# Weights of the two hidden layers prepared among the main steps, and batch-norm scalars by per-partition operands

## The chip, the cores and the metric

The kernel runs on one core of one Trainium2 chip. The metric is the time of one execution in device microseconds; 502.96 us is the median of three executions of the kernel before. The change is judged by the same number.

## The reference

A recommendation model for a batch of 512 with 39 categorical fields of 1000 values each and embeddings of 16 numbers. The part that fills most of the time is a first dense layer over 2 x 741 x 16 products of field pairs; behind it stand two hidden layers of 400 x 400 and one output row, each of the three 400-wide layers followed by a batch norm over the batch and a ReLU:

```python
p = proj[:, I_IDX] * v[:, J_IDX]                       # 741 pairs x 16, for xe and for x_sen
x_con = jnp.concatenate([_bilinear_all(xe, Wb1), _bilinear_all(x_sen, Wb2)], axis=1)
h = x_con
for w, b, g, be in ((mw0, mb0, g0, be0), (mw1, mb1, g1, be1), (mw2, mb2, g2, be2)):
    h = jax.nn.relu(_bn(h @ w.T + b, g, be))           # _bn: g * (h - mean) * rsqrt(var + EPS) + be
return h @ mw3.T + mb3
```

## The kernel before, in words

Every float32 product is done as three products of rounded parts: a value is split into a high part (a ScalarE copy to the rounded type) and a low part (VectorE: value minus high part), and TensorE computes high x high, high x low and low x high.

**Start.** 18 of the 39 fields are looked up with one-hot matmuls from a table held in SBUF (`table`, `select`, `x_rows`, `slot_bit`, `halves`), the rest with indirect DMAs of GpSimd.

**Main steps.** 52 steps (numbered 0 to 51, 26 for each of the two branches) run over tiles of 128 products. Step n takes 3 or 4 tiles (`TILES`): SyncE issues the weights of the step into `w_raw[n % 2]` and the operands into `opB` (L376, L387; L392 to L402 for the "diag" steps, which use `opA` and `opC`), VectorE makes the products (L826), ScalarE makes `w_hi` (L671) and `feat_hi` (L673), VectorE makes `w_lo` (L915) and `feat_lo` (L918), and TensorE multiplies (L1073 to L1075) into four sum banks. ScalarE's `w_hi` of step n waits until TensorE has finished step n-2, so it comes at the moment when TensorE goes over to step n-1. On VectorE the order in a step is product, `w_lo`, `feat_lo`. The order of the steps is walked by each engine in its own program; work that goes between steps (transposes, projections, the gate, DMAs of diag steps) is put there by hand: `beside(plan, after, ...)` enters it into the plan of one engine behind step `after`, and `walk` cuts the runs of equal steps at such a place. Runs of more than two steps are hardware loops.

**Tail.** Step 51 ends bank by bank; ScalarE copies each bank (L686), TensorE transposes the sums into four column banks (L1128), and keeps itself awake with 12 spare matmuls. Then come three batch norms and two hidden layers. Each layer has four column blocks c of 100 channels. For each block VectorE does bn_stats (L943) and bn_aggr (L946), ScalarE the square root of the variance (L694, `root`), VectorE five more small operations on 100 x 1 numbers (L955, L956, L960, L961, L962, `scale_and_shift`), then ScalarE applies scale, shift and ReLU twice: rounded into `feat_hi` (L705) and in full into `feat` (L709). GpSimd makes `feat_lo` of blocks 0 to 2 (L544), VectorE that of block 3 (L973). `link` is an operation after which VectorE waits for its completion before it goes on:

```python
link(dve.tensor_tensor(col(2), mean_var[:, c, 0:1], bias, ALU.add))
dve.tensor_tensor(col(3), bias, col(2), ALU.subtract).then_inc(dve_chain, 1)
chain[0] += 1
dve.wait_ge(root_ready, OC * layer + c + 1)
link(dve.reciprocal(col(0), col(0)))
link(dve.tensor_tensor(col(1), gain, col(0), ALU.mult))
dve.scalar_tensor_tensor(out=col(4), in0=col(3), scalar=col(1), in1=beta, op0=ALU.mult, op1=ALU.add)
```

TensorE does 48 matmuls of 512 columns for a hidden layer (L1159): k = 0 and 1 high parts for all four output blocks (16), their low parts (8), then six matmuls for each output block with k = 2 and 3. So output block 0 is complete after 30 matmuls, and each further one after six more. The last three small matmul groups (L1187) make the output row.

**Weights of the hidden layers, before.** They use the main steps' buffers as steps 52 and 53: SyncE issues 640 KB each (L507) when `w_lo` of step n-2 is done, ScalarE makes the high part (L681), the low part is made by VectorE for layer 0 (L936) and by GpSimd for layer 1 (L549); the two operations of layer 1 stand behind the activations of layer 0 in the programs of ScalarE and GpSimd.

Of the kernel before, what the change touches and what calls it, by code (L numbers as in the profile page):

```python
# [19 lines left out]
HIDDEN = 400  # L20
EPS = 1e-5
P = 128
BT = BATCH // P
# [5 lines left out]
OC = 4  # L29
CH = HIDDEN // OC  # L30
PICKED = 18
# [90 lines left out]


for n in diag_steps():
    if n > EARLY_STEPS:
        place_diag(n, 3 if STEPS[n % NSTEP][1] in (1, 3) else 2)
# [52 lines left out]
def build(nc, x_in, xt_in, emb_in, sen_w_in, sen_b_in, wb_in, w0_in, w12_in, w3_in, b3_in, affine_in, y_out):  # L179
# [15 lines left out]
    with ctx:  # L195
# [20 lines left out]
        zmax = sb("zmax", [P, BT * FIELDS])  # L216
        gate_t = sb("gate_t", [FIELDS, 3, BATCH])
        emb_t = sb("emb_t", [P, 2, BATCH])
# [9 lines left out]

        h0_b = opB[:, 0, :, 0:HIDDEN]

        x_raw = sb("x_raw", [P, BATCH], i32)
        x_digit = sb("x_digit", [P, BATCH], i32)
        x_rows = sb("x_rows", [P, BATCH], bf16)
        shift = sb("shift", [P, 1], i32)
# [10 lines left out]
        own = sb("own", [P, PICKED], bf16)  # L245
        select = sb("select", [P, PICKED, P], bf16)
        slot_bit = sb("slot_bit", [P, 3, TT // 2, BT, PICKED], i32)
        halves = sb("halves", [P, TT // 2 * BT, PICKED, CHANNELS])
        table = sb("table", [TR, PICKED, TT * CHANNELS])
        opC = sb("opC", [P, TMAX, BATCH])  # L250
        onehot = opC[0:TR, 0:LOOKUPS, :]
        stats = sb("stats", [CH, OC, 6])
        mean_var = sb("mean_var", [CH, OC, 2])
        norm = sb("norm", [CH, 5, OC])
        eps = sb("eps", [CH, 1])
        unused = sb("unused", [CH, 1])
        y_sb = sb("y_sb", [1, BATCH])

# [54 lines left out]
        feat_hi_ready = sem("feat_hi_ready")  # L313
        feat_lo_ready = sem("feat_lo_ready")
        w_hi_ready = sem("w_hi_ready")
        w_lo_ready = sem("w_lo_ready")
# [43 lines left out]
        def _(sp):  # L360
# [124 lines left out]
            diag_shifted(0, 1)  # L485
            for what, n0, count in walk(BESIDE_SP):
                if what != "run":
                    diag(n0, count)
                    continue
                br, m0 = divmod(n0, NSTEP)  # L490
# [23 lines left out]
        def _(pool):  # L514
# [38 lines left out]
        @block.scalar  # L553
        def _(act):
# [101 lines left out]
            act.wait_ge(const_in, 16 * 5)  # L656
            beside_steps = {"turn": turn, "project": project, "gate": gate}

# [17 lines left out]

            def hidden_weights(layer):
                n = NB * NSTEP + layer
                act.wait_ge(w_in[n % 2], 16 * (n // 2 + 1))
                act.wait_ge(step_done, n - 1)  # L680
                act.activation(w_hi[0:CH, n % 2, :, :], w_raw[0:CH, n % 2, :, :], ACT.Copy).then_inc(w_hi_ready, 1)  # L681

            hidden_weights(0)
            for t in range(BT):
                act.wait_ge(acc_done, t + 1)
                act.activation(h0_b[:, t, :], acc[t][:, 0:HIDDEN], ACT.Copy).then_inc(h0_copied, 1)  # L686
            for layer in range(3):
                src = bank[4:8] if layer % 2 == 0 else bank[0:4]

                def root(c):  # L690
                    act.wait_ge(var_ready, OC * layer + c + 1)
                    if layer >= 1:
                        act.wait_ge(norm_ready, OC * (layer - 1) + c + 1)
                    act.activation(norm[:, 0, c:c + 1], mean_var[:, c, 1:2], ACT.Sqrt, bias=eps[:, :]).then_inc(root_ready, 1)  # L694

                root(0)
                for c in range(OC):
                    if layer == 2 and c == 1:
                        root(1)
                    if layer == 2 and 1 <= c < OC - 1:  # L700
                        root(c + 1)
                    act.wait_ge(norm_ready, OC * layer + c + 1)
                    if layer < 2:

                        act.activation(feat_hi[0:CH, layer, c, :], src[c][0:CH, :], ACT.Relu,  # L705
                                       bias=norm[:, 4, c:c + 1], scale=norm[:, 1, c:c + 1]).then_inc(act_hi_ready, 1)
# [11 lines left out]
        def _(dve):  # L718
# [173 lines left out]
            early_low(2, 2)  # L892

            for what, *args in walk(BESIDE_DVE):
                if what != "run":
                    gate(*args)
                    continue
# [27 lines left out]
            def link(ins):  # L925
# [7 lines left out]

            n = NB * NSTEP
            dve.wait_ge(w_hi_ready, n + 1)
            dve.tensor_tensor(w_lo[0:CH, n % 2, :, :], w_raw[0:CH, n % 2, :, :],  # L936
                              w_hi[0:CH, n % 2, :, :].bitcast(fp32), ALU.subtract).then_inc(w_lo_ready, 1)
            for layer in range(3):
# [9 lines left out]
                def scale_and_shift(c):  # L948
# [15 lines left out]

# [13 lines left out]
        def _(pe):  # L978
# [176 lines left out]
            for layer in range(2):  # L1155
# [5 lines left out]

                pe.wait_ge(w_lo_ready, NB * NSTEP + layer + 1)
                for k in range(OC // 2):
                    pe.wait_ge(act_hi_ready, OC * layer + k + 1)
                    for c in range(OC):
                        product(k, c, w_hi, feat_hi, start=(k == 0))
                        product(k, c, w_lo, feat_hi)
                for k in range(OC // 2):
                    pe.wait_ge(act_lo_ready, (OC - 1) * layer + k + 1)
                    for c in range(OC):  # L1170
                        product(k, c, w_hi, feat_lo)
                for c in range(OC):
                    for k in range(OC // 2, OC):
                        if c == 0:
                            pe.wait_ge(act_hi_ready, OC * layer + k + 1)
                        product(k, c, w_hi, feat_hi)
                        product(k, c, w_lo, feat_hi)
                    for k in range(OC // 2, OC):
                        if c == 0 and k < OC - 1:
                            pe.wait_ge(act_lo_ready, (OC - 1) * layer + k + 1)  # L1180
                        elif c == 0:
                            pe.wait_ge(last_lo_ready, layer + 1)
                        last = product(k, c, w_hi, feat_lo, stop=(k == OC - 1))
                    last.then_inc(h_ready, 1)
# [70 lines left out]
```

## Time and profile before

| what | value |
|---|---|
| median of three executions | 502.96 us (502.63 to 503.43) |
| the profiled execution, its own time | 502.16 us |
| span from first to last instruction in it | 500.3 us |
| main steps end, TensorE | about 462.5 us |
| first batch norm and hidden layer 0, until TensorE starts layer 1 | 463.4 to 480.4 us |
| hidden layer 1 and the last batch norm, until the output is stored | 480.4 to 500.3 us |

The start times in the rows are microseconds from the start of the span. The profiled execution's own time is 1.86 us more than its span, for what lies before the first and behind the last instruction. "Idle before" in square brackets is the time in which the engine had nothing running just before the row's instruction, and what released it.

### The profile page before, as it was taken

The numbers are of one execution on the slowest core, as the hardware profiler recorded it, in microseconds if no ns is written. First come the engines' busy times: TensorE is split into PE (matmuls) and PEld (weight loads), VectorE is DVE, ScalarE is ACT, GpSimd is POOL, SyncE is SP. The second block draws the span as 40 slices with busy tenths as digits, with TensorE's granted clock in tenths as the row PEclk, the third lists the DMA queues.
The fourth block names the chain that finished last, engine by engine and source line by source line (L and its number), as shares of the span: only waits on it lengthen the run. The fifth ranks groups of instructions, "written<-read, shape, count | busy, mean of one in ns | idle before, by whom it ended". The sixth has DMA issues, their size and how long they took to land.

```text
span 500.3 us, 6647 instructions
## 1 busy us (share of the span) xinstructions
PE 484.1 (97%) x2612; PEld 457.5 (91%) x2612; DVE 351.0 (70%) x323; ACT 214.0 (43%) x203; POOL 123.6 (25%) x103
## 2 busy tenths in 40 slices
PE   8999679999999999999999999999999999999887
PEld 5889679999999999999999999999999999999653
DVE  6778386847777875767658776667778867671785
ACT  5854334324444543434453525244444333432653
POOL 6788788888810000000000000000000000000350
PEclk9999889999999999999999999999999999999989
DMA  8378976345486455236899482424854633321000
GB/s 208 95 233 229 308 234 224 105 140 159 130 253 201 174 166 161 86 130 238 286 314 311 135 296 88 141 83 133 262 178 173 205 123 118 143 71 33 0 1 1
DMA packets 36296, 82.12 MB, mean 164 GB/s; under 512 B 6044, under 2 KB 9638, under 8 KB 36271
## 3 DMA queue, kind: packets, MB, share of 16 engines
q1 hardware_dynamic: 29839, 74.07, 46.9%
q10 hardware_dynamic: 3744, 7.01, 3.9%
q0 software_dynamic: 2688, 0.69, 1.4%
q8 instruction: 17, 0.28, 0.2%
q14 instruction: 8, 0.07, 0.0%
HBM read 70.68 MB, written 6.88 MB: 155 GB/s over the span
## 4 chain that ended last, share of the span: by engine, by line
PE 82%; DVE 7%; SPq 4%; DMA 3%; ACT 2%; issue 1%; ACTq 0%
PE looked L1073 13%; PE looked L1074 12%; PE looked L1075 12%; PE distance L1073 12%; PE distance L1075 12%; PE distance L1074 12%; DMA opC<-blocks 2%; DMA w_raw<-in_w 2%; PE looked L1159 1%; DVE halves L790 1%; PE looked L1004 1%; PE tail L1159 1%; DVE stats L943 1%; DVE feat_lo L918 1%; DVE norm L955 1%
## 5 line engine op out<-in xcount | busy, mean ns | idle before, releaser
L915 DVE TENSOR_TENSOR w_lo<-w_raw,w_hi 128x1600 fp32r<-128x1600 f32 (+2 forms) x49 | 80.6, 1646 | 98.6 <-ACT w_hi L671 98.6
L1073 PE MATMUL looked<-w_hi,feat_hi 128*128 128x400 f32 (+1 forms) x364 | 128.6, 353 | 8.0 <-DVE feat_lo L918 4.4
L671 ACT ACTIVATE w_hi<-w_raw 128x1600 fp32r<-128x1600 f32 (+2 forms) x48 | 67.0, 1396 | 161.5 <-PE distance L1075 150.5
L1074 PE MATMUL looked<-w_lo,feat_hi 128*128 128x400 f32 (+1 forms) x364 | 126.1, 346 | 0.0
L1075 PE MATMUL looked<-w_hi,feat_lo 128*128 128x400 f32 (+1 forms) x364 | 126.0, 346 | 0.0
L1073 PE MATMUL distance<-w_hi,feat_hi 128*128 128x400 f32 (+1 forms) x364 | 125.5, 345 | 0.0
L1075 PE MATMUL distance<-w_hi,feat_lo 128*128 128x400 f32 (+1 forms) x364 | 125.3, 344 | 0.0
L1074 PE MATMUL distance<-w_lo,feat_hi 128*128 128x400 f32 (+1 forms) x364 | 124.8, 343 | 0.0
L536 POOL DMA_INDIRECT rows_b<-in_emb,table_row x84 | 110.2, 1312 | 25.6 <-issue 25.3
L918 DVE TENSOR_TENSOR feat_lo<-feat,feat_hi 128x2048 fp32r<-128x2048 f32 (+2 forms) x49 | 101.1, 2064 | 1.2 <-ACT feat_hi L673 1.0
L544 POOL TENSOR_TENSOR feat_lo<-feat,feat_hi 100x512 fp32r<-100x512 f32 x6 | 7.7, 1285 | 334.8 <-ACT feat L709 334.8
L826 DVE TENSOR_TENSOR feat<-proj_t,opB 128x2048 f32<-128x2048 f32 (+1 forms) x40 | 82.8, 2071 | 4.1 <-DMA opB<-blocks 4.1
L673 ACT ACTIVATE feat_hi<-feat 128x2048 fp32r<-128x2048 f32 (+2 forms) x48 | 82.3, 1715 | 5.3 <-DVE feat L826 5.3
L1073 PEld LDWEIGHTS looked<-w_hi,feat_hi 128*128 128x128 f32 (+1 forms) x364 | 68.8, 189 | 13.2 <-issue 8.7
L1074 PEld LDWEIGHTS looked<-w_lo,feat_hi 128*128 128x128 f32 (+1 forms) x364 | 68.9, 189 | 0.7 <-issue 0.7
L1075 PEld LDWEIGHTS looked<-w_hi,feat_lo 128*128 128x128 f32 (+1 forms) x364 | 69.0, 189 | 0.0
L1073 PEld LDWEIGHTS distance<-w_hi,feat_hi 128*128 128x128 f32 (+1 forms) x364 | 68.9, 189 | 0.0
L1074 PEld LDWEIGHTS distance<-w_lo,feat_hi 128*128 128x128 f32 (+1 forms) x364 | 68.7, 189 | 0.0
L1075 PEld LDWEIGHTS distance<-w_hi,feat_lo 128*128 128x128 f32 (+1 forms) x364 | 68.5, 188 | 0.0
L826 DVE TENSOR_TENSOR feat<-opA,opC 128x2048 f32<-128x2048 f32 (+2 forms) x9 | 17.9, 1991 | 4.8 <-DMA opC<-blocks 4.8
L574 ACT ACTIVATE proj_t<-looked 128x512 f32<-128x512 f32 (+1 forms) x9 | 5.4, 596 | 29.1 <-PE looked L1004 29.1
L1041 PEld LDWEIGHTS looked<-table,opC 125*128 125x128 f32 x128 | 16.8, 191 | 1.1 <-issue 0.3
(148 smaller groups left out, 308.5 us busy)
## 6 DMA issues: line engine op xcount, KB each, us to landing
w_raw<-in_w SPq DMA_DIRECT2D x30, 800.0 KB
w_raw<-in_w SPq DMA_DIRECT2D x20, 600.0 KB
opB<-blocks SPq DMA_DIRECT2D x30, 256.0 KB, 4.5
opC<-blocks SPq DMA_DIRECT2D x7, 768.0 KB, 7.5
opB<-blocks SPq DMA_DIRECT2D x9, 512.0 KB, 5.7
blocks<-emb_t ACTq DMA_DIRECT2D x7, 512.0 KB, 4.1
opB<-blocks SPq DMA_DIRECT2D x2, 1024.0 KB, 9.6
blocks<-proj_t ACTq DMA_DIRECT2D x7, 256.0 KB, 3.8
```

The source lines that it names most:

```text
L536: pool.indirect_dma_start(rows_b[:, t, CHANNELS * (f - BLOCK_PICKED):CHANNELS * (f - BLOCK_PICKED + 1)], None, emb_in, bass.IndirectOffset ...
L544: pool.tensor_tensor(feat_lo[0:CH, layer, c, :], feat[0:CH, layer, c, :], feat_hi[0:CH, layer, c, :].bitcast(fp32), ALU.subtract).then_inc ...
L671: act.activation(w_hi[0:R, s, 0:T, :], w_raw[0:R, s, 0:T, :], ACT.Copy).then_inc(w_hi_ready, 1)
L673: act.activation(feat_hi[0:R, s, 0:T, :], feat[0:R, s, 0:T, :], ACT.Copy).then_inc(feat_hi_ready, 1)
L826: dve.tensor_tensor(dst, a, b, ALU.mult).then_inc(feat_ready, 1)
L915: dve.tensor_tensor(w_lo[0:R, s, 0:T, :], w_raw[0:R, s, 0:T, :], w_hi[0:R, s, 0:T, :].bitcast(fp32), ALU.subtract).then_inc(w_lo_ready, 1)
L918: dve.tensor_tensor(feat_lo[0:R, s, 0:T, :], feat[0:R, s, 0:T, :], feat_hi[0:R, s, 0:T, :].bitcast(fp32), ALU.subtract).then_inc(feat_lo_r ...
L1041: last = pe.matmul(out, onehot[:, f % LOOKUPS, b * P:(b + 1) * P], table[:, f, :].rearrange("p (t e) -> p t e", t=TT), start=True, stop=True)
L1073: pe.matmul(out, hi, w_hi[0:R, s, q, :], start=start, stop=False)
L1074: pe.matmul(out, hi, w_lo[0:R, s, q, :], start=False, stop=False)
L1075: last = pe.matmul(out, lo, w_hi[0:R, s, q, :], start=False, stop=False)
L1159: return pe.matmul(dst[c][0:CH, :], weights[0:CH, layer, k, c * CH:(c + 1) * CH], inputs[0:CH, layer, k, :], start=start, stop=stop)
```

## The change

The weights of both hidden layers get buffers of their own: one DMA of 1.28 MB brings them into a part of `halves` behind main step 31, ScalarE makes their high parts behind steps 33 and 35, VectorE their low parts behind steps 34 and 36. To make room, buffers of the start (`x_raw`, `x_rows`, `select`, `x_digit`, `slot_bit`, `table`) and `y_sb` become views of `opB`, `gate_all` and `proj_t`. In `scale_and_shift` the two-tensor operations become `tensor_scalar` operations, which take one 100 x 1 input tensor and 100 x 1 columns as per-partition scalars; there are still five operations, with two `link`s where there were three. The matmuls are the same, with `mlp_hi` and `mlp_lo` in place of `w_hi` and `w_lo`.

```diff
+MLP_AFTER = 31
+for layer in range(2):
+    beside(BESIDE_ACT, MLP_AFTER + 2 + 2 * layer, "mlp", layer)
+    beside(BESIDE_DVE, MLP_AFTER + 3 + 2 * layer, "mlp", layer)
+beside(BESIDE_SP, MLP_AFTER, "mlp")
...
+        mlp_hi = sb("mlp_hi", [P, 2, OC, HIDDEN], fp32r)
+        mlp_lo = sb("mlp_lo", [P, 2, OC, HIDDEN], fp32r)
...
+        x_raw = opB[:, 1, 3, :].bitcast(i32)
+        x_rows = flat(opB[:, 1, :, :])[:, 5 * BATCH // 2:3 * BATCH].bitcast(bf16)
+        select = flat(opB[:, 1, :, :])[:, 0:PICKED * P // 2].bitcast(bf16).rearrange("p (f x) -> p f x", f=PICKED)
+        x_digit = gate_all[:, 0, :].bitcast(i32)
+        y_sb = gate_all[0:1, 0, :]
...
+        mlp_raw = halves[:, BT:TT // 2 * BT, :, :].rearrange("p x f e -> p (x f e)")[:, 0:2 * OC * HIDDEN].rearrange(
+            "p (l k o) -> p l k o", l=2, k=OC)
...
+            def mlp():
+                sp.wait_ge(halved, 3 * len(GROUPS))
+                sp.dma_start(mlp_raw[0:CH, :, :, :].rearrange("p l k o -> p (l k) o"), w12_in).then_inc(mlp_in, 16)
...
-            for layer in range(2):
-                n = NB * NSTEP + layer
-                sp.wait_ge(w_lo_ready, n - 1)
-                sp.dma_start(w_raw[0:CH, n % 2, :, :], w12_in[:, OC * layer:OC * (layer + 1), :]).then_inc(w_in[n % 2], 16)
...
-                if layer == 0:
-                    n = NB * NSTEP + 1
-                    pool.wait_ge(w_hi_ready, n + 1)
-                    pool.tensor_tensor(w_lo[0:CH, n % 2, :, :], w_raw[0:CH, n % 2, :, :],
-                                       w_hi[0:CH, n % 2, :, :].bitcast(fp32), ALU.subtract).then_inc(w_lo_ready, 1)
...
+            def mlp(layer):
+                act.wait_ge(mlp_in, 16)
+                act.activation(mlp_hi[0:CH, layer, :, :], mlp_raw[0:CH, layer, :, :], ACT.Copy).then_inc(mlp_hi_ready, 1)
...
-            hidden_weights(0)
...
-                if layer == 0:
-                    hidden_weights(1)
...
+            def mlp(layer):
+                dve.wait_ge(mlp_hi_ready, layer + 1)
+                dve.tensor_tensor(mlp_lo[0:CH, layer, :, :], mlp_raw[0:CH, layer, :, :],
+                                  mlp_hi[0:CH, layer, :, :].bitcast(fp32), ALU.subtract).then_inc(mlp_lo_ready, 1)
...
-                    link(dve.tensor_tensor(col(2), mean_var[:, c, 0:1], bias, ALU.add))
-                    dve.tensor_tensor(col(3), bias, col(2), ALU.subtract).then_inc(dve_chain, 1)
+                    dve.tensor_scalar(col(2), mean_var[:, c, 0:1], bias, bias, ALU.add, ALU.subtract).then_inc(dve_chain, 1)
                     chain[0] += 1
-
                     dve.wait_ge(root_ready, OC * layer + c + 1)
                     link(dve.reciprocal(col(0), col(0)))
-                    link(dve.tensor_tensor(col(1), gain, col(0), ALU.mult))
-                    dve.scalar_tensor_tensor(out=col(4), in0=col(3), scalar=col(1), in1=beta, op0=ALU.mult,
-                                             op1=ALU.add).then_inc(norm_ready, 1)
+                    dve.tensor_scalar(col(1), col(0), gain, None, ALU.mult).then_inc(dve_chain, 1)
+                    chain[0] += 1
+                    link(dve.tensor_scalar(col(3), col(0), gain, -1.0, ALU.mult, ALU.mult))
+                    dve.tensor_scalar(col(4), col(2), col(3), beta, ALU.mult, ALU.add).then_inc(norm_ready, 1)
```

## Rows read from the trace of the kernel before

**Rows 1.** Windows: busy us (instructions) of PE, PEld, DVE, ACT, POOL; granted clock; DMA share; GB/s.

```profile
100.00:462.00 362.00, 361.80 (x1981) 355.03 (x1980) 252.48 (x140) 144.71 (x109) 32.33 (x25) 1.00 0.53 170
480.40:492.00 11.60, 11.55 (x43) 8.10 (x44) 8.64 (x30) 6.96 (x13) 3.85 (x3) 0.85 0.01 2
```

**Rows 2.** Timeline of SyncE's queue around steps 29 to 31: start, us, what was issued.

```profile
262.76 7.08 SPq L376 DMA_DIRECT2D w_raw<-in_w  x2
279.12 0.38 SPq L387 DMA_DIRECT2D opB<-blocks  x1
```

**Rows 3.** Timeline of ScalarE: high parts of the weights of steps 29, 34 and 38.

```profile
275.27 1.54 ACT L671 ACTIVATE w_hi<-w_raw 128x1600 fp32r<-128x1600 f32 x1 [5.86 <-DMA w_raw<-in_w]
...
317.85 1.21 ACT L671 ACTIVATE w_hi<-w_raw 128x1200 fp32r<-128x1200 f32 x1 [5.44 <-PE distance L1075]
...
346.10 1.21 ACT L671 ACTIVATE w_hi<-w_raw 128x1200 fp32r<-128x1200 f32 x1 [3.94 <-PE distance L1075]
```

**Rows 4.** Timeline of VectorE: low parts of steps 35 and 37.

```profile
327.76 1.41 DVE L915 TENSOR_TENSOR w_lo<-w_raw,w_hi 128x1200 fp32r<-128x1200 f32 x1 [3.87 <-ACT w_hi L671]
...
340.81 1.41 DVE L915 TENSOR_TENSOR w_lo<-w_raw,w_hi 128x1200 fp32r<-128x1200 f32 x1 [1.72 <-ACT w_hi L671]
342.19 1.76 DVE L918 TENSOR_TENSOR feat_lo<-feat,feat_hi 128x1536 fp32r<-128x1536 f32 x1
```

**Rows 5.** Timeline of all engines: batch norm in front of hidden layer 0, blocks 1 and 2.

```profile
465.23 0.69 DVE L943 BATCH_NORM_STATS2 stats<-looked 100x6 f32<-100x512 f32 x1
...
466.17 0.29 ACT L694 ACTIVATE norm<-mean_var,eps 100x1 f32<-100x1 f32 x1
...
466.50 0.17 DVE L960 RECIPROCAL norm<-norm 100x1 f32<-100x1 f32 x1
...
466.89 0.22 DVE L962 SCALAR_TENSOR_TENSOR norm<-norm,affine 100x1 f32<-100x1 f32 x1
...
467.02 0.69 DVE L943 BATCH_NORM_STATS2 stats<-tail 100x6 f32<-100x512 f32 x1
...
469.01 1.29 POOL L544 TENSOR_TENSOR feat_lo<-feat,feat_hi 100x512 fp32r<-100x512 f32 x1 [0.50 <-ACT feat L709]
469.02 1.30 DVE L962 SCALAR_TENSOR_TENSOR norm<-norm,affine 100x1 f32<-100x1 f32 x1
...
470.24 0.68 DVE L943 BATCH_NORM_STATS2 stats<-tail 100x6 f32<-100x512 f32 x1
```

**Rows 6.** Timeline of all engines: end of hidden layer 0, start of layer 1.

```profile
472.15 0.78 ACT L705 ACTIVATE feat_hi<-tail,norm 100x512 fp32r<-100x512 f32 x1
...
474.89 0.70 DVE L943 BATCH_NORM_STATS2 stats<-looked 100x6 f32<-100x512 f32 x1 [0.57 <-PE looked L1159]
...
475.10 3.65 POOL L549 TENSOR_TENSOR w_lo<-w_raw,w_hi 100x1600 fp32r<-100x1600 f32 x1 [1.61 <-ACT w_hi L681]
...
475.63 0.18 DVE L946 BATCH_NORM_AGGREGATE mean_var<-stats 100x2 f32<-100x6 f32 x1
...
475.85 2.93 DVE L955 TENSOR_TENSOR norm<-mean_var,affine 100x1 f32<-100x1 f32 x1
...
478.40 0.63 PE L1159 MATMUL distance<-feat_lo,w_hi 100*100 100x512 f32 x2
...
480.44 0.45 PE L1159 MATMUL looked<-feat_hi,w_hi 100*100 100x512 f32 x1 [1.41 <-ACT feat_hi L705]
```

**Rows 7.** Timeline of all engines: two matmuls of hidden layer 1, one behind the other.

```profile
487.62 0.39 PE L1159 MATMUL looked<-feat_hi,w_hi 100*100 100x512 f32 x1
487.85 0.39 PE L1159 MATMUL looked<-feat_hi,w_lo 100*100 100x512 f32 x1
```

**Rows 8.** Timeline of all engines: last batch norm.

```profile
491.99 0.70 DVE L943 BATCH_NORM_STATS2 stats<-tail 100x6 f32<-100x512 f32 x1
```

**Rows 9.** Groups of VectorE by form: line, shape, count, busy us, mean ns of one.

```profile
L755 DVE TENSOR_SCALAR x_digit<-x_raw,shift,keep 128x512 int32<-128x512 int32 x1 | 0.5, 534 | 0.0
L744 DVE TENSOR_SCALAR one_less<-lane_sum 128x1 f32<-128x1 f32 x1 | 0.2, 154 | 0.0
```

More of the change, by code:

```diff
@@ L216, in build @@
         zmax = sb("zmax", [P, BT * FIELDS])
-        gate_t = sb("gate_t", [FIELDS, 3, BATCH])
+        gate_all = sb("gate_all", [P, 3, BATCH])
+        gate_t = gate_all[0:FIELDS, :, :]
         emb_t = sb("emb_t", [P, 2, BATCH])
@@ L229, in build @@
         h0_b = opB[:, 0, :, 0:HIDDEN]
-        x_raw = sb("x_raw", [P, BATCH], i32)
-        x_digit = sb("x_digit", [P, BATCH], i32)
-        x_rows = sb("x_rows", [P, BATCH], bf16)
+        mlp_hi = sb("mlp_hi", [P, 2, OC, HIDDEN], fp32r)
+        mlp_lo = sb("mlp_lo", [P, 2, OC, HIDDEN], fp32r)
+        flat = lambda tile: tile.rearrange("p t b -> p (t b)")
+        table = proj_t[0:TR, 1, :, :].rearrange("p j b -> p (j b)")[:, 0:PICKED * TT * CHANNELS].rearrange("p (f x) -> p f x", f=PICKED)
+        x_raw = opB[:, 1, 3, :].bitcast(i32)
[3 more added lines that the diff above has]
+        y_sb = gate_all[0:1, 0, :]
+        bits = 3 * TT // 2 * BT * PICKED
+        slot_bit = flat(gate_all[:, 1:3, :])[:, 0:bits].bitcast(i32).rearrange("p (l t b f) -> p l t b f", l=3, t=TT // 2, b=BT)
         shift = sb("shift", [P, 1], i32)
@@ L245, in build @@
         own = sb("own", [P, PICKED], bf16)
-        select = sb("select", [P, PICKED, P], bf16)
-        slot_bit = sb("slot_bit", [P, 3, TT // 2, BT, PICKED], i32)
         halves = sb("halves", [P, TT // 2 * BT, PICKED, CHANNELS])
-        table = sb("table", [TR, PICKED, TT * CHANNELS])
         opC = sb("opC", [P, TMAX, BATCH])
         onehot = opC[0:TR, 0:LOOKUPS, :]
+        mlp_raw = halves[:, BT:TT // 2 * BT, :, :].rearrange("p x f e -> p (x f e)")[:, 0:2 * OC * HIDDEN].rearrange(
+            "p (l k o) -> p l k o", l=2, k=OC)
         stats = sb("stats", [CH, OC, 6])
@@ L256, in build @@
         unused = sb("unused", [CH, 1])
-        y_sb = sb("y_sb", [1, BATCH])
         looked = [ctx.enter_context(nc.psum_tensor(f"looked{i}", [P, GROUP, 512], fp32)) for i in range(2)]
@@ L314, in build @@
         feat_lo_ready = sem("feat_lo_ready")
+        mlp_in = sem("mlp_in")
+        mlp_hi_ready = sem("mlp_hi_ready")
+        mlp_lo_ready = sem("mlp_lo_ready")
         w_hi_ready = sem("w_hi_ready")
@@ L485, in _ @@
             diag_shifted(0, 1)
-            for what, n0, count in walk(BESIDE_SP):
+            def mlp():
+                sp.wait_ge(halved, 3 * len(GROUPS))
+                sp.dma_start(mlp_raw[0:CH, :, :, :].rearrange("p l k o -> p (l k) o"), w12_in).then_inc(mlp_in, 16)
+            beside_steps = {"diag": diag, "mlp": mlp}
+            for what, *args in walk(BESIDE_SP):
                 if what != "run":
-                    diag(n0, count)
+                    beside_steps[what](*args)
                     continue
+                n0, count = args
                 br, m0 = divmod(n0, NSTEP)
@@ L656, in _ @@
             act.wait_ge(const_in, 16 * 5)
-            beside_steps = {"turn": turn, "project": project, "gate": gate}
+            def mlp(layer):
+                act.wait_ge(mlp_in, 16)
+                act.activation(mlp_hi[0:CH, layer, :, :], mlp_raw[0:CH, layer, :, :], ACT.Copy).then_inc(mlp_hi_ready, 1)
+            beside_steps = {"turn": turn, "project": project, "gate": gate, "mlp": mlp}
             for what, *args in walk(BESIDE_ACT):
@@ L675, in _ @@
                     over_run(act, n0, count, body)
[L677 to L681, printed above, removed]
-            hidden_weights(0)
             for t in range(BT):
@@ L892, in _ @@
             early_low(2, 2)
+            def mlp(layer):
+                dve.wait_ge(mlp_hi_ready, layer + 1)
+                dve.tensor_tensor(mlp_lo[0:CH, layer, :, :], mlp_raw[0:CH, layer, :, :],
+                                  mlp_hi[0:CH, layer, :, :].bitcast(fp32), ALU.subtract).then_inc(mlp_lo_ready, 1)
             for what, *args in walk(BESIDE_DVE):
                 if what != "run":
-                    gate(*args)
+                    (gate if what == "gate" else mlp)(*args)
                     continue
@@ L932, in _ @@
             dve.wait_ge(const_in, 16 * 5)
[L934 to L937, printed above, removed]
             for layer in range(3):
@@ L1160, in product @@
                                      inputs[0:CH, layer, k, :], start=start, stop=stop)
-                pe.wait_ge(w_lo_ready, NB * NSTEP + layer + 1)
+                pe.wait_ge(mlp_lo_ready, layer + 1)
                 for k in range(OC // 2):
@@ L1165, in _ @@
                     for c in range(OC):
-                        product(k, c, w_hi, feat_hi, start=(k == 0))
-                        product(k, c, w_lo, feat_hi)
+                        product(k, c, mlp_hi, feat_hi, start=(k == 0))
+                        product(k, c, mlp_lo, feat_hi)
                 for k in range(OC // 2):
@@ L1170, in _ @@
                     for c in range(OC):
-                        product(k, c, w_hi, feat_lo)
+                        product(k, c, mlp_hi, feat_lo)
                 for c in range(OC):
@@ L1175, in _ @@
                             pe.wait_ge(act_hi_ready, OC * layer + k + 1)
-                        product(k, c, w_hi, feat_hi)
-                        product(k, c, w_lo, feat_hi)
+                        product(k, c, mlp_hi, feat_hi)
+                        product(k, c, mlp_lo, feat_hi)
                     for k in range(OC // 2, OC):
@@ L1182, in _ @@
                             pe.wait_ge(last_lo_ready, layer + 1)
-                        last = product(k, c, w_hi, feat_lo, stop=(k == OC - 1))
+                        last = product(k, c, mlp_hi, feat_lo, stop=(k == OC - 1))
                     last.then_inc(h_ready, 1)
```

## The prediction, on record before the changed kernel was run

> **What bounds the kernel now.** I read the windows first [rows 1]: from 100 to 462 us TensorE is busy 361.80 of 362.00 us at a granted clock of 1.00. In that stretch work can be added to the other engines for nothing as long as it stays under TensorE, and nothing can be won there. What is left to win is the tail, where TensorE waits. The timeline of all engines tells how. Three things are to be seen in it.
>
> First, the small VectorE operations of the batch norm run long wherever GpSimd runs. The scalar_tensor_tensor takes 0.22 us alone and 1.30 us when it starts at 469.02, just behind a GpSimd subtraction that lasts from 469.01 to 470.30; it ends with it [rows 5]. The tensor_tensor of L955 takes 2.93 us, from 475.85 to 478.78, and GpSimd's low part of the layer 1 weights lasts from 475.10 to 478.75 [rows 6]. Inside the same GpSimd operation the bn_aggr at 475.63, with one input tensor, takes its usual 0.18 us. So what waits is the operation with two input tensors in SBUF, not VectorE as such. In the trace every small operation that ran long did so in this way.
>
> Second, TensorE has finished hidden layer 0 long before it can start layer 1. Its last two matmuls begin at 478.40; matmuls are 0.23 us apart [rows 7], so the next could begin at 478.86. It begins at 480.44, released by `feat_hi` [rows 6].
>
> Third, the granted clock is 0.85 in layer 1 and not 1.00 [rows 1]. Output block 2 is complete after 42 matmuls: 480.44 + 42 x 0.2315 + 0.2 gives 490.35 (0.2 is the last one's run-out and signal), and its bn_stats begins at 491.99 [rows 6 to 8]. So 1.6 us go to matmuls at a low clock, behind the gap in front of 480.44.
>
> **The change, part by part.**
>
> *The weights among the main steps.* SyncE issues one DMA more behind the operands of step 31, that is at 279.5 [rows 2]. Nothing behind it in the queue is due soon: step 32's weights are issued some 7 us later. Its duration is bounded by a neighbour: the 800 KB of step 29's weights, the second of a pair issued over 262.76 to 269.84, held ScalarE until 275.27, so at most about 5.8 us [rows 2, 3]; 1.28 MB at that rate are 9.3 us, landed by 289. ScalarE wants them when it is through with step 33, at 317.85 - 5.44 = 312.4 [rows 3]: no wait. ScalarE's two copies cost 1.5 us each (as the 128x1600 copy at 275.27) and fall into 5.44 and 3.94 us of idle time [rows 3]. VectorE's two subtractions cost 1.8 us each: the same instruction of 1600 columns is in the trace at 1.82, and by columns 1.41 x 1600/1200 is 1.88 [rows 4]. The first falls into 3.87 us of idle time. The second stands in front of step 37's product, where only 1.72 us are idle, so `w_lo` of step 37 comes about 0.1 us late and `feat_lo` ends near 344.1 instead of 343.95 [rows 4]; TensorE begins step 37 when ScalarE makes the high part of step 38, at 346.1 [rows 3]. That leaves 2 us. I take 0 for the whole part in the main steps; if the cover of 2 us were gone, each further microsecond on VectorE would be one of TensorE's. The copies and subtractions that disappear in front of the tail lay beside step 51's matmuls and give 0. The buffers that become views carry the same shapes with the same waits: 0, bounded by what the first 60 us could show, which is nothing that I can name.
>
> *The five small operations.* The prices of a tensor_scalar: 0.154 us with immediates on 128x1; the one with two per-partition scalars takes 0.534 us for 512 columns [rows 9]. A two-tensor operation needs 1.04 ns a column (1.76 - 1.41 us for 336 more [rows 4]); at that rate the 512 alone would fill 0.533, so this one takes two at a time, 0.267, and 0.267 are fixed, 0.11 more than 0.154. So I take 0.055 for each per-partition scalar (the scalar_tensor_tensor with one is also 0.06 above a tensor_tensor's 0.16), and 0.26, 0.21, 0.21 and 0.26 us for the four. The reciprocal stays where it is, since ScalarE's root (begun 466.17, 0.29 us) releases it at 466.50 [rows 5]. From there, before: two linked steps to the last operation, 0.39; its end at 0.61; next bn_stats at 0.52. After: 0.19 to the first, 0.13 to the second, which need not wait (0.22-us operations let the next one in 0.09 us before their end [rows 5]), 0.24 to the last, then 0.26: end at 0.82, next bn_stats at 0.74. So each block costs **0.22 us more** in its period and 0.21 at its end. The bounds: with scalars free, 0.02; with every operation waiting for its predecessor, 0.33.
>
> Here a rule speaks against the change. The rows show that an operation which waits for nothing starts before the one in front has ended, by 0.09 us. The Trainium skill, VectorE: DVE Perf Modes, Rules for kernel authors, says of chained operations to minimize their count, not their semaphores. By it one `link` less buys nothing, and the change would give 2.6 us in place of 3.4. The trace has it the other way, but only for pairs without a per-partition scalar in front.
>
> *Layer 0.* Block 2's period is 3.22 us (467.02 to 470.24), an undisturbed one 1.79 (465.23 to 467.02) [rows 5]: freed of GpSimd it gives back 1.43. Four blocks pay 0.22: 0.87. The last `feat_hi` begins **0.56** earlier, at 471.6 [rows 6], and everything behind it with it; GpSimd's third subtraction then ends (472.8) before VectorE's L973 begins (473.1), so no new collision.
>
> *Between the layers.* bn_stats of block 0 begins at 474.3; its variance is there 0.96 later and `feat_hi` from 476.5 to 477.25. TensorE is then still in layer 0, until 478.3 (478.86 - 0.56). The wait of 480.44 - 478.86 = **1.58 us** is gone. In what follows I step through blocks of 2.0 us: block 3's `feat_hi` ends at 483.3, wanted by TensorE at 484.3; its low part ends at 484.7, wanted at 485.0. TensorE is the bound of layer 1, by 0.3 us.
>
> *The clock.* With no gap in front of it layer 1 should run at the rate of [rows 7]: **1.6 us** less.
>
> *Last batch norm.* Three of its periods are a chain of VectorE alone, and the root is early there: in each the new operations cost 0.14. Loss **0.42**.
>
> Sum: 0.56 + 1.58 + 1.6 - 0.42 = 3.3 us; with the rounding left in, 3.4. From the profiled execution's 502.16 that is 498.8; the three executions' median, 502.96, stands 0.8 above it, and so the time to expect as a median is **499.6 us**. By the bounds of the small operations the gain is 2.6 to 4.5 us (498.5 to 500.4).
>
> **The rivals.**
>
> *The tensor_scalars wait for GpSimd too.* Then only the 3.65-us subtraction is out of the way. For it: no tensor_scalar lies beside a GpSimd subtraction in this trace. Against it: the bn_aggr at 475.63 with its one input goes through [rows 6]. Layer 0 would keep its 1.43 and lose 0.87, layer 1 would start at 479.7, and in layer 1 TensorE would have to wait about 1.2 us for block 3's low part; with the clock's 1.6 and the loss of 0.42 the gain is 0.9: **502.1 us**. The Trainium skill, SBUF — State Buffer, Who interferes with whom, counts tensor_scalar among the operations that can take the port pair shared with GpSimd, in its two-port modes; a 100x1 operand has no dimension that could be split, so by its condition this would not happen here. Chance 0.12.
>
> *The clock still falls.* TensorE keeps short waits in layer 0 (for block 3), and no row shows how much idling it bears. Then 1.6 of the gain are lost, whatever the place: **501.2 us**. For it speaks that the clock fell only 1.2 us after a gap of 1.41 us, on top of those; against it that the gap itself goes and that the waits in layer 0 alone brought no fall before. Chance 0.12.
>
> *Slower: ScalarE stands at the weights' DMA.* Its wait stands in front of the high part of step 34, and behind that VectorE and TensorE's step 34. It decides only from the point where the transfer lands after 316 us, 37 us after its issue; another 4 us go into the lead over TensorE, and 4 more to use up the gain. At 325 us of landing the kernel would be slower: landed at 328, say, **503 us and more**, 504 to 506 with a wait of 5. For it speaks only that the size is 1.6 times a step's. Chance 0.02.
>
> *The last operations or the start cost something unseen*: 0.02, either side.
>
> **How the numbers follow.** My case has 0.72, and gives the time. The range goes from 498.3, which is the low bound of the small operations with the scatter between executions (0.3 to 0.5 us), to 501.3, which takes in the case of the clock; what is left out is the first rival and the slower one. A difference of 0.2% is 1.0 us, about what can be told from no change; faster means under 501.95. Faster: my case, the clock's, and a part of the first rival (whose 502.1 lies near the bound), 0.88; the same 0.09; slower 0.03.
>
> **What would show it.** Windows of the main steps: TensorE busy at 361.8 of 362 again, ScalarE's and VectorE's new rows of 1600 columns behind steps 33 to 36. In the tail: no small VectorE operation over 0.3 us beside a GpSimd subtraction; block periods of 2.0 us; no TensorE wait between the layers; layer 1's matmuls 0.23 us apart throughout at a granted clock of 1.00. Wrong would be: tensor_scalars that end with GpSimd's operation; a period of 1.8 or of 2.1 (my price of the scalars); TensorE waiting in layer 1 for a low part; any new wait between 300 and 350 us.

## The result, and the profile after

The changed kernel takes 499.13 us (median of ten executions, 497.78 to 501.99) against 503.34 us for the kernel before (ten executions, 501.75 to 504.24). The ratio is 0.9924, with a 95% interval of 0.9906 to 0.9942: faster by 2.9 to 4.7 us (the medians differ by 4.2; the two profiled spans, 500.3 and 497.2, by 3.1). The forecast was 3.4 us and 499.6. The profiled execution of the changed kernel took 498.98 us, with a span of 497.2.

The windows, as in [rows 1]: columns are the window and its length, busy us (instructions) of PE, PEld, DVE, ACT and POOL, the granted clock, the DMA share, GB/s.

```profile
100.00:462.00 362.00, 361.80 (x1981) 355.03 (x1980) 254.30 (x141) 146.16 (x110) 31.40 (x25) 1.00 0.53 170
478.40:490.00 11.60, 11.60 (x51) 7.86 (x50) 8.70 (x32) 6.72 (x13) 3.88 (x3) 1.00 0.01 2
490.00:497.20 7.20, 3.65 (x8) 0.26 (x6) 2.77 (x13) 3.31 (x5) 0.00 (x0) 1.00 0.00 0
```

TensorE is busy 361.80 of 362 us in the main steps, exactly as before, with VectorE 1.8 and ScalarE 1.5 us busier inside the window. That is one subtraction and one copy, not two of each: in the kernel before, the pair of layer 0 lay in this window too, at its end (VectorE's from 454.57 to 456.39). In layer 1 the granted clock is 1.00 (2.4 GHz) where it was 0.85.

The moved work, in the timelines of SyncE, ScalarE and VectorE:

```profile
279.21 0.40 SPq L504 DMA_DIRECT2D halves<-in_w  x1
```

```profile
312.42 1.53 ACT L671 ACTIVATE mlp_hi<-halves 100x1600 fp32r<-100x1600 f32 x1
317.95 1.21 ACT L687 ACTIVATE w_hi<-w_raw 128x1200 fp32r<-128x1200 f32 x1 [4.01 <-PE distance L1081]
...
346.20 1.21 ACT L687 ACTIVATE w_hi<-w_raw 128x1200 fp32r<-128x1200 f32 x1 [3.74 <-PE distance L1081]
```

```profile
322.25 1.82 DVE L903 TENSOR_TENSOR mlp_lo<-halves,mlp_hi 100x1600 fp32r<-100x1600 f32 x1
...
337.44 1.82 DVE L903 TENSOR_TENSOR mlp_lo<-halves,mlp_hi 100x1600 fp32r<-100x1600 f32 x1
339.18 1.75 DVE L833 TENSOR_TENSOR feat<-proj_t,opB 128x1536 f32<-128x1536 f32 x1
340.92 1.41 DVE L927 TENSOR_TENSOR w_lo<-w_raw,w_hi 128x1200 fp32r<-128x1200 f32 x1
342.49 1.76 DVE L930 TENSOR_TENSOR feat_lo<-feat,feat_hi 128x1536 fp32r<-128x1536 f32 x1 [0.16 <-ACT feat_hi L689]
```

ScalarE does not wait for the DMA at 312.42, and its idle time in front of step 34 goes from 5.44 us [rows 3] to 4.01. The one place that is tight is step 37: `feat_lo` ends at 344.25 (0.3 us later than from [rows 4]), and TensorE's first matmul of the step begins at 346.00, 1.75 us later:

```profile
346.00 0.34 PE L1079 MATMUL looked<-w_hi,feat_hi 128*128 128x400 f32 x1
```

The tail, in the timeline of all engines (GpSimd's subtraction against VectorE's small operations, answering to [rows 5]):

```profile
467.62 1.29 POOL L561 TENSOR_TENSOR feat_lo<-feat,feat_hi 100x512 fp32r<-100x512 f32 x1 [328.90 <-ACT feat L718]
467.65 0.69 DVE L951 BATCH_NORM_STATS2 stats<-tail 100x6 f32<-100x512 f32 x1
...
468.60 0.27 DVE L962 TENSOR_SCALAR norm<-mean_var,affine 100x1 f32<-100x1 f32 x1
468.92 0.16 DVE L965 RECIPROCAL norm<-norm 100x1 f32<-100x1 f32 x1
469.12 0.21 DVE L966 TENSOR_SCALAR norm<-norm,affine 100x1 f32<-100x1 f32 x1
469.25 0.20 DVE L968 TENSOR_SCALAR norm<-norm,affine 100x1 f32<-100x1 f32 x1
469.49 0.27 DVE L969 TENSOR_SCALAR norm<-norm,affine 100x1 f32<-100x1 f32 x1
469.64 1.29 POOL L561 TENSOR_TENSOR feat_lo<-feat,feat_hi 100x512 fp32r<-100x512 f32 x1 [0.73 <-ACT feat L718]
469.68 0.69 DVE L951 BATCH_NORM_STATS2 stats<-tail 100x6 f32<-100x512 f32 x1
```

The tensor_scalar at 468.60 lies wholly inside GpSimd's 467.62 to 468.91 and takes its 0.27 us; the tensor_scalars with one per-partition scalar take 0.20 to 0.21. The block period is 2.03 us. The passage from layer 0 to layer 1 and the end of layer 1, answering to [rows 6 to 8]:

```profile
474.57 0.70 DVE L951 BATCH_NORM_STATS2 stats<-looked 100x6 f32<-100x512 f32 x1 [0.57 <-PE looked L1165]
...
478.07 0.62 PE L1165 MATMUL distance<-feat_lo,mlp_hi 100*100 100x512 f32 x2
...
478.53 0.39 PE L1165 MATMUL looked<-feat_hi,mlp_hi 100*100 100x512 f32 x1
478.76 0.39 PE L1165 MATMUL looked<-feat_hi,mlp_lo 100*100 100x512 f32 x1
...
484.30 0.69 DVE L979 TENSOR_TENSOR feat_lo<-feat,feat_hi 100x512 fp32r<-100x512 f32 x1 [1.52 <-ACT feat L718]
...
484.97 0.62 PE L1165 MATMUL looked<-feat_lo,mlp_hi 100*100 100x512 f32 x2
```

TensorE goes from one layer into the other without a gap. The low part of block 3 is ready at 484.99, for the second of the two matmuls that begin at 484.97, due at 485.20: 0.2 us of slack.

To compare kernels without what happens in the first 100 us, I take the **tail**: from the first bn_stats to the end of the span.

| us from the first bn_stats | before | changed | gain | forecast |
|---|---|---|---|---|
| layer 0's block 0 complete (bn_stats) | 11.47 | 10.98 | 0.49 | 0.56 |
| TensorE starts layer 1 | 17.02 | 14.94 | 2.08 | 2.14 |
| from there to the last norm's first bn_stats | 8.77 | 7.10 | 1.67 | 1.6 |
| from there to the end of the span | 11.09 | 11.57 | -0.48 | -0.42 |
| tail | 36.88 | 33.61 | 3.27 | 3.4 |

The gain of the first line is part of that of the second. 0.17 us more passed before the first bn_stats (463.42 and 463.59), which gives the spans' 3.1. Of the kernel before there is one trace, so its 36.88 stands on one execution.

### The profile page after: what moved, and what is told of

It reads as the page before. It is cut to its first block, busy times and chain, and to the rows that moved or that the text cites. A ratio compares the mean times of both kernels' runs of the same rounds, so it can differ in the third digit from the quotient of the medians.

```text
span 497.2 us, 6630 instructions
## 1 busy us (share of the span) xinstructions
PE 481.9 (97%) x2612; PEld 456.4 (92%) x2612; DVE 349.9 (70%) x324; ACT 214.1 (43%) x203; POOL 118.9 (24%) x102
## 4 chain that ended last, share of the span: by engine, by line
PE 85%; DVE 5%; SPq 4%; ACT 2%; DMA 2%; issue 1%; ACTq 0%; DVEq 0%
PE looked L1079 13%; PE looked L1080 12%; PE looked L1081 12%; PE distance L1079 12%; PE distance L1081 12%; PE distance L1080 12%; PE looked L1047 2%; DMA opC<-blocks 2%; PE looked L1165 1%; DVE stats L951 1%; PE looked L1010 1%; DVE feat_lo L930 1%; SPq L466 1%; SPq L467 1%; SPq L498 1%
## 5 line engine op out<-in xcount | busy, mean ns | idle before, releaser
L553 POOL DMA_INDIRECT rows_b<-in_emb,table_row x84 | 109.1, 1299 | 25.6 <-issue 25.3
L1047 PEld LDWEIGHTS looked<-proj_t,opC 125*128 125x128 f32 x128 | 16.8, 192 | 0.9 <-issue 0.3
```

The source lines that it names most:

```text
L553: pool.indirect_dma_start(rows_b[:, t, CHANNELS * (f - BLOCK_PICKED):CHANNELS * (f - BLOCK_PICKED + 1)], None, emb_in, bass.IndirectOffset ...
L1047: last = pe.matmul(out, onehot[:, f % LOOKUPS, b * P:(b + 1) * P], table[:, f, :].rearrange("p (t e) -> p t e", t=TT), start=True, stop=True)
```

## The experiments

Each ratio is to the kernel before on the same chip, with its 95% interval in brackets; each tail is read from one profiled execution.

**The changed kernel again** (twice, unedited).

> The changed kernel again, as the yardstick of this call. By tail is meant the time from the first bn_stats to the end of the span: 36.9 us in the trace of the kernel before, 33.6 in that of the changed one. Both theories: tail 33.6 +- 0.1, ratio 0.992 +- 0.002.

> The changed kernel once more, as the yardstick of the run before: tail 33.6, ratio 0.992 to 0.994.

Measured: ratios 0.9936 (0.9911 to 0.9960) and 0.9929 (0.9907 to 0.9951), tails 33.55 and 33.62. The tail repeats to 0.1 us, where the executions of the changed kernel on one chip scatter over 2.6 to 4.2. What moves is in front: the first bn_stats lay between 463.2 and 465.3 us in the profiles (467.2 in that of the last experiment, which has a wait put into its main steps), while the longest wait of TensorE in the first 100 us, for a `feat_lo` of the main steps, was 4.3 us in the changed kernel's trace and 5.2 and 3.5 in these two. So I read stages from the profiles, and the sign from the ratios.

**Only the weights moved.** `scale_and_shift` as before:

```diff
-                    dve.tensor_scalar(col(2), mean_var[:, c, 0:1], bias, bias, ALU.add, ALU.subtract).then_inc(dve_chain, 1)
...
+                    link(dve.tensor_tensor(col(2), mean_var[:, c, 0:1], bias, ALU.add))
+                    dve.tensor_tensor(col(3), bias, col(2), ALU.subtract).then_inc(dve_chain, 1)
```

> The weights of the hidden layers among the main steps, the five small operations as before. Theory (either half is enough, because the two remove the same wait and with it the same fall of the clock): layer 0 as before, bn_stats of layer 1 at 11.5 us from the first; L955's 2.93 us gone; TensorE goes from layer 0 into layer 1 without a wait, 0.57 us later than in the changed kernel; its matmuls 0.23 us apart throughout; the small operations of block 2 still wait for GpSimd in both layers (about 1.3 and 0.4 us), without holding TensorE in layer 1; last batch norm 0.4 shorter than in the changed kernel. Tail 33.7, the whole about 3.2 us under the kernel before. Rival (the gains of the halves add up to the 3.3, and the small operations carry a part of it): tail 34.5 or more.

Measured: 499.63 us, ratio 0.9932 (0.9906 to 0.9958), tail 34.1; layer 1 starts at 15.43, 0.49 behind the changed kernel, at the full clock. The collisions of block 2 are there in the timeline:

```profile
479.26 1.28 POOL L561 TENSOR_TENSOR feat_lo<-feat,feat_hi 100x512 fp32r<-100x512 f32 x1 [5.19 <-ACT feat L718]
...
480.02 0.54 DVE L963 TENSOR_TENSOR norm<-mean_var,affine 100x1 f32<-100x1 f32 x1
...
481.06 1.30 DVE L970 SCALAR_TENSOR_TENSOR norm<-norm,affine 100x1 f32<-100x1 f32 x1
481.06 1.29 POOL L561 TENSOR_TENSOR feat_lo<-feat,feat_hi 100x512 fp32r<-100x512 f32 x1 [0.51 <-ACT feat L718]
...
486.42 0.47 PE L1167 MATMUL looked<-feat_lo,mlp_hi 100*100 100x512 f32 x1 [0.17 <-DVE feat_lo L981]
```

I had expected them to leave TensorE alone in layer 1; the last row shows that they reach it: TensorE waits for block 3's low part and block 0 is complete 0.4 us later than by TensorE's own pace (22.93 - 15.43 = 7.50 against 7.10). The tail is 0.4 us longer than I had expected, and still brings 2.8 of the 3.3 us.

**Only the tensor_scalars.** The kernel before with the new five lines:

```diff
-                    link(dve.tensor_tensor(col(2), mean_var[:, c, 0:1], bias, ALU.add))
-                    dve.tensor_tensor(col(3), bias, col(2), ALU.subtract).then_inc(dve_chain, 1)
+                    dve.tensor_scalar(col(2), mean_var[:, c, 0:1], bias, bias, ALU.add, ALU.subtract).then_inc(dve_chain, 1)
...
```

> The kernel before with the tensor_scalar form of the five operations; the weights of layer 1 still go through ScalarE and GpSimd (3.65 us) between the layers. Theory (either half is enough): the tensor_scalars pass beside the 3.65-us subtraction, so feat_hi of layer 1 is there by 13.9 us from the first bn_stats; TensorE then starts layer 1 when GpSimd has the low part, at about 15.0 us, against 14.9 in the changed kernel; no fall of the clock; tail 33.7, about 3.2 us under the kernel before. Rival (the halves add up): the long GpSimd operation still costs, layer 1 starts 1.5 us late and the clock falls behind it, tail 36.0 to 36.9. A second rival, that tensor_scalars wait for a long GpSimd operation though not for the short ones: L955's successor lasts 2.9 us and the tail is 36.9 or more.

Measured: 499.79 us, ratio 0.9944 (0.9920 to 0.9968), tail 33.68: 3.2 of 3.3 us.

```profile
476.51 3.65 POOL L549 TENSOR_TENSOR w_lo<-w_raw,w_hi 100x1600 fp32r<-100x1600 f32 x1 [1.82 <-ACT w_hi L681]
...
477.25 0.27 DVE L954 TENSOR_SCALAR norm<-mean_var,affine 100x1 f32<-100x1 f32 x1
477.57 0.17 DVE L957 RECIPROCAL norm<-norm 100x1 f32<-100x1 f32 x1
```

The tensor_scalar passes beside the same 3.65-us subtraction behind which the tensor_tensor stood 2.93 us [rows 6]. The subtraction, left in place, ends at 480.16 and holds TensorE for a last 0.1 us. So either half of the change alone brings most of the gain, 2.8 and 3.2 us: both take away the wait of L955.

**Spare matmuls in the gap.** The kernel before, with

```diff
                     last.then_inc(h_ready, 1)
+                if layer == 0:
+                    for _ in range(6):
+                        pe.matmul(bank[4][0:CH, :], w_hi[0:CH, 0, 0, 0:CH], feat_hi[0:CH, 0, 0, :], start=True, stop=True)
```

> The kernel before with six spare matmuls of 512 columns behind hidden layer 0, into a bank that layer 1 overwrites. They fill the 1.4 us in which TensorE waited for feat_hi and do nothing else. Theory (the fall of the granted clock in layer 1 came from that gap and cost 1.6 us): layer 1 still starts 17.0 us from the first bn_stats, its matmuls are 0.23 us apart throughout, tail 35.3, the whole 1.6 us under the kernel before. Rival (the clock falls in any case for the idling inside layer 0, which the spare matmuls leave): tail 36.9, the same slow stretch.

Measured: 502.86 us, ratio 0.9999 (0.9980 to 1.0018), tail 36.76. Neither theory: the clock stays at 1.00 throughout layer 1 and the time does not change. The windows and the timeline show why.

```profile
482.50:485.00 2.50, 2.50 (x12) 1.76 (x11) 2.33 (x7) 1.59 (x3) 1.99 (x2) 1.00 0.00 0
485.00:487.50 2.50, 2.50 (x12) 1.65 (x10) 2.15 (x8) 1.89 (x4) 0.58 (x2) 1.00 0.00 0
```

```profile
486.64 0.62 PE L1159 MATMUL tail<-feat_lo,w_hi 100*100 100x512 f32 x2
487.10 0.39 PE L1159 MATMUL looked<-feat_hi,w_hi 100*100 100x512 f32 x1
487.33 0.39 PE L1159 MATMUL looked<-feat_hi,w_lo 100*100 100x512 f32 x1
...
488.19 0.47 PE L1159 MATMUL looked<-feat_hi,w_hi 100*100 100x512 f32 x1 [0.47 <-ACT feat_hi L705]
...
489.59 0.48 PE L1159 MATMUL looked<-feat_lo,w_hi 100*100 100x512 f32 x1 [0.36 <-DVE feat_lo L973]
```

TensorE, now fast, runs up against the high and the low part of block 3, which the chain of VectorE and ScalarE delivers no earlier than before. In the kernel before, at the low clock, TensorE came to the same low part just after it was ready (matmuls 0.43 us apart; the low part made from 487.81 to 488.50, for the second of the two matmuls that begin at 488.54, due at 488.77):

```profile
483.71 0.63 PE L1159 MATMUL looked<-feat_hi,w_hi 100*100 100x512 f32 x1
484.14 0.63 PE L1159 MATMUL looked<-feat_hi,w_lo 100*100 100x512 f32 x1
...
487.81 0.69 DVE L973 TENSOR_TENSOR feat_lo<-feat,feat_hi 100x512 fp32r<-100x512 f32 x1 [1.52 <-ACT feat L709]
...
488.54 0.63 PE L1159 MATMUL looked<-feat_lo,w_hi 100*100 100x512 f32 x2
```

The last norm's first bn_stats begins 25.67 us behind the first one, against 25.79: in these two traces the fall of the clock had cost 0.1 us, not 1.6. By its interval the ratio allows a gain of 1.0 us at most (0.9980).

**Tensor_scalars in layer 1 only**, on the kernel before (the new lines under `if layer == 1:`, the old ones under `else:`).

> The kernel before with the tensor_scalar form in layer 1 only; layer 0 and the last batch norm have the old operations, the weights their old place. Theory (the kernel before is bound in layer 1 by the chain of VectorE and ScalarE, which starts 2.8 us late behind GpSimd's 3.65-us subtraction and waits 1.5 us more at block 2; free of both, TensorE is the bound): layer 0 0.5 longer than in the scalars-only kernel, the last batch norm 0.4 shorter, tail 33.7, all of the gain. Rival (the freed layer 0 is needed too for TensorE to run without waits): tail 34.2 or more.

Measured: 500.25 us, ratio 0.9947 (0.9925 to 0.9970), tail 33.71; layer 1 starts at 15.42. So the new operations in layer 1 alone bring 3.2 of the 3.3 us; what they bring in layer 0 (0.5 us) and what they lose in the last norm (0.4) cancel.

**A gap in the changed kernel.**

```diff
                 pe.wait_ge(mlp_lo_ready, layer + 1)
+                if layer == 1:
+                    pe.wait_ge(act_hi_ready, OC * layer + 2)
```

> The changed kernel, in which TensorE waits in front of layer 1 for feat_hi of block 1 as well: it starts 1.1 us later than it could (16.0 us from the first bn_stats, against 14.9), with nothing else changed. Tail is 33.6 us in the changed kernel. Theory (in the changed kernel TensorE is the bound of layer 1, so here a late start and a fall of the clock both cost, which they did not in the kernel before): with a gap of 1.1 us and a fall as long as before, tail 36.2; without a fall 34.6. Rival (VectorE's chain is the bound here too): tail 33.6 to 33.8.

Measured: 500.03 us, ratio 0.9959 (0.9936 to 0.9981), tail 34.69. Layer 1 starts at 16.04, 1.1 us late, of which TensorE stood idle for 0.93; the clock did not fall (0.23 us from matmul to matmul, 1.00 in every window), and the 1.1 us stand in the tail undiminished.

```profile
479.25 0.45 PE L1165 MATMUL looked<-feat_hi,mlp_hi 100*100 100x512 f32 x1 [0.93 <-issue]
```

```profile
482.50:485.00 2.50, 2.50 (x12) 1.80 (x11) 0.69 (x1) 1.38 (x2) 1.06 (x1) 1.00 0.00 0
```

TensorE is the bound of layer 1 in the changed kernel.

**One more link.**

```diff
-                    dve.tensor_scalar(col(1), col(0), gain, None, ALU.mult).then_inc(dve_chain, 1)
-                    chain[0] += 1
+                    link(dve.tensor_scalar(col(1), col(0), gain, None, ALU.mult))
```

> The changed kernel with the product of gain and reciprocal made a link, so that VectorE waits for its end in front of the next product, which does not need it. Theory (a wait costs about 0.11 us a block, since an operation that waits for nothing starts before the one in front has ended): block period 2.14 in place of 2.03, layer 0 0.44 later, layer 1 0.2 more for its block 3, last batch norm 0.33 more: tail 34.5. Rival (by the Trainium skill, VectorE: DVE Perf Modes, Rules for kernel authors, the number of operations counts and not that of the semaphores): period 2.03, tail 33.6.

Measured: 501.25 us, ratio 0.9968 (0.9940 to 0.9995), tail 35.0, period 2.16.

```profile
468.42 0.17 DVE L965 RECIPROCAL norm<-norm 100x1 f32<-100x1 f32 x1
468.62 0.22 DVE L966 TENSOR_SCALAR norm<-norm,affine 100x1 f32<-100x1 f32 x1
468.88 0.21 DVE L967 TENSOR_SCALAR norm<-norm,affine 100x1 f32<-100x1 f32 x1
469.13 0.27 DVE L968 TENSOR_SCALAR norm<-norm,affine 100x1 f32<-100x1 f32 x1
```

From the first product to the second are 0.26 us, where 469.12 to 469.25 are 0.13 in the changed kernel. With the number of operations unchanged the tail is 1.4 us longer: the waits count here. It is more than my 0.9: layer 0 lost 0.52 where I had 0.44, the last norm 0.44 for 0.33, and layer 1 0.44 for 0.2, since its slack of 0.2 us was soon used up and TensorE then waited for the low part of block 3.

**Four operations for five.** The mean is no longer rounded by adding and subtracting the bias.

```diff
-                    dve.tensor_scalar(col(2), mean_var[:, c, 0:1], bias, bias, ALU.add, ALU.subtract).then_inc(dve_chain, 1)
+                    dve.tensor_scalar(col(2), mean_var[:, c, 0:1], -1.0, None, ALU.mult).then_inc(dve_chain, 1)
...
-                    dve.tensor_scalar(col(1), col(0), gain, None, ALU.mult).then_inc(dve_chain, 1)
-                    chain[0] += 1
-                    link(dve.tensor_scalar(col(3), col(0), gain, -1.0, ALU.mult, ALU.mult))
-                    dve.tensor_scalar(col(4), col(2), col(3), beta, ALU.mult, ALU.add).then_inc(norm_ready, 1)
+                    link(dve.tensor_scalar(col(1), col(0), gain, None, ALU.mult))
+                    dve.tensor_scalar(col(4), col(2), col(1), beta, ALU.mult, ALU.add).then_inc(norm_ready, 1)
```

> The changed kernel with four small operations for five: the mean is negated ahead of the reciprocal (an immediate, 0.15 us, where the operation with two per-partition scalars took 0.27), and the second product with gain falls away. Behind the reciprocal 0.69 us to the end in place of 0.82. Theory (the small operations are on the path in layer 0 and in the last batch norm, with 0.13 us for each block in layer 0 and 0.23 for each of three periods at the end): layer 0 0.5 us shorter, the last batch norm 0.7 shorter, tail 32.4, the whole 1.2 us under the changed kernel and 4.4 to 5 under the kernel before. Rival (TensorE or ScalarE takes over in layer 0): 0.7 only, tail 32.9.

> The four-operation form again, now timed beside the changed kernel on one chip. Its tail was 32.5 against 33.6 us. Theory: 1.1 us under the changed kernel, ratio to the kernel before lower by 0.002. Rival (the scatter between executions, which comes from the first 70 us, hides it): ratios that overlap.

Measured: 498.80 us, ratio 0.9923 (0.9895 to 0.9951), and 498.91 us, ratio 0.9922 (0.9893 to 0.9950), tails 32.51 and 32.52: 1.1 us less than the changed kernel's (0.5 in layer 0, 0.6 in the last norm). In the second of the two runs the changed kernel stood beside it on the same chip, with a median of 498.90 us and a ratio of 0.9929. So the 1.1 us over the changed kernel are in the profiles alone; the executions do not show them, as the rival had it. A gain over the kernel before they do show.

**The cover in the main steps.** The changed kernel with the low part of layer 1's weights made three times behind step 36, all into the same place (`spare_out` is `mlp_lo[0:CH, 1, :, :]`, where the operation writes anyway):

```diff
+                if layer == 1:
+                    for i in range(2):
+                        dve.tensor_tensor(spare_out[:, :, :], mlp_raw[0:CH, layer, :, :],
+                                          mlp_hi[0:CH, layer, :, :].bitcast(fp32), ALU.subtract).then_inc(extra, 1)
+                        dve.wait_ge(extra, i + 1)
```

> The changed kernel with the low part of layer 1's weights made three times behind step 36, 3.65 us more on VectorE. Theory (in the main steps the moved work is covered by VectorE's lead over TensorE, which is about 1.8 us at step 37 in the changed kernel: feat_lo ends at 344.25, TensorE begins the step at 346.0): TensorE waits once, about 1.9 us in front of step 37, and the main steps end that much later; the following steps show no wait. Rival (the lead is larger than the rows say, or later steps pass on more than one wait): no wait, or more than 2.2 us in all.

Measured: 502.62 us in a single execution, from which no ratio can be had; the trace is what counts. The waits of TensorE between 100 and 462 us (line waited for, us in total, times, longest):

```profile
PE looked L1086 <- DVE feat_lo L937: 2.1, 2, 1.9
```

The wait of 1.9 us stands in front of step 37; the other 0.2 is there in both kernels.

```profile
347.67 1.76 DVE L937 TENSOR_TENSOR feat_lo<-feat,feat_hi 128x1536 fp32r<-128x1536 f32 x1 [0.24 <-ACT feat_hi L691]
...
349.57 0.42 PE L1086 MATMUL looked<-w_hi,feat_hi 128*128 128x400 f32 x1 [1.95 <-DVE feat_lo L937]
```

With 3.65 us more on VectorE, TensorE lost 1.9. So the moved work is free by a lead of about 1.8 us, and two more microseconds of it on VectorE at this place would have begun to cost TensorE time.

## Why the prediction was right, and the step that was not

- **Main steps, 0:** right, with TensorE's 361.80 us unchanged; the cover that was named, 2 us in front of step 37, measured 1.75.
- **The small operations:** priced at 0.26 and 0.21, measured 0.27 and 0.20 to 0.21; the block period 0.22 to 0.24 longer, as said. The four-operation kernel has the price of a tensor_scalar with an immediate on 100x1 in its own rows, 0.15 us. The part on the wait that is saved is confirmed by the linked kernel, which loses 0.13 us a block. The remark that the saving shows only where the operation in front has no per-partition scalar does not fit the forecast's own rows: the scalar_tensor_tensor at 466.89 has one and lets the next operation in 0.09 us before its end [rows 5]. The rule of the Trainium skill, VectorE: DVE Perf Modes, Rules for kernel authors, would have given 2.6 us in all; here the trace does not follow it: with the same number of operations and one `link` more the tail is 1.4 us longer.
- **Who waits for GpSimd:** right. The rival that tensor_scalars wait too falls with the rows at 468.60 and with the 3.65-us case.
- **Layer 0, the passage, the last norm:** 0.49, 2.08 and -0.48 against 0.56, 2.14 and -0.42. The 0.07 in layer 0 is the block period, 2.03 and not 2.01.
- **The clock, 1.6 us:** the size came out (1.67), the reason did not stand. I took the fall of the clock for the cause of layer 1's length. In the kernel before two things ended within 0.3 us of each other: TensorE slowed by its clock, and the low part of block 3, made from 487.81 to 488.50 for a matmul due at 488.77 (the rows stand with the spare matmuls). Taking the fall away alone brings 0.1 us (spare matmuls). The stage became shorter because the chain of VectorE and ScalarE was freed as well: of 2.77 us at L955 and 1.4 at layer 1's block 2, with layer 0's 0.49 on top and 0.87 for the dearer operations taken off, 3.8 together; its last subtraction begins 3.68 us earlier (20.71 us from the first bn_stats against 24.39). The matmul that needs it is due 3.74 us earlier (21.61 against 25.35), by the start 2.08 us earlier and the full clock, so the chain still comes in time, now by 0.21 us where it was 0.27. The forecast had stepped through this chain for the kernel after and found it 0.3 us ahead of TensorE's need, but had not asked it of the kernel before. Its time for the kernel after rests on that stepping and came out; as the price of the clock alone the 1.6 us are right by luck.
- **The rival of the clock** would have cost its full 1.6 us only in the changed kernel, where TensorE is the bound. That is argued from the 1.1 us of the gap, which the tail kept in full; no run shows a fall there, with or without the gap. When the clock falls in the tail is not settled by these runs.
- **What I had not seen** is that the parts of the change overlap: each alone brings 2.8 to 3.2 us of the 3.3.

## What to carry to other kernels

Before a slow clock or a wait is priced at its length, step through the other chain that meets it at the same place, in the kernel before as well as after: where both end within a few tenths of a microsecond, taking one of them away brings no more than those tenths (the clock alone brought 0.1 us here; the chain freed while the clock still falls was not run). A short operation with two SBUF tensors behind the start of a GpSimd subtraction lasted here until that subtraction ended (1.30 and 2.93 us in place of 0.22 and 0.16); the same arithmetic with per-partition scalars costs 0.05 to 0.06 us for each scalar and no wait. Work moved under a bound engine should be put where the rows show idle time of its own size, and the lead of that engine over the bound one should be known.

## What the runs showed of the hardware that was not expected

- The granted clock fell from 2.4 to 1.2 GHz behind TensorE's idle 1.41 us in front of layer 1 in the kernel before, for the matmuls from about 481.7 to 485.3; not with that gap filled, and not behind 0.93 us of idling at the same place in the changed kernel. Each of the three is one trace.
- A semaphore wait between two small VectorE operations costs 0.13 us when the first has a per-partition scalar (0.26 us from start to start, 468.62 to 468.88 in the linked kernel, against 0.13, 469.12 to 469.25 in the changed one).
- A GpSimd subtraction of 100x1600 beside tensor_scalars takes its 3.65 us all the same, and the tensor_scalar its 0.27 (the kernel before with the tensor_scalars alone): neither slows the other.
